# First-phase attention weights prepared on scalar and tensor engine, and w1 and w3 rounded by the scalar engine, in a four-stage transformer kernel

## The diff under test

ScalarE's scaling and summing of the 24 heads of q and k moves into the recurrence stage (nine heads in each of the last two rounds, six after the sums of |w|), and those sums move ahead of the last reciprocals. The loads of the weights are issued in that stage too. In the ternary stage ScalarE rounds w1 and w3 (add a constant, then `Sign`), scales v and makes all upper parts; GpSimd only scales 24 sums. The lower parts are made in the quantising stage: TensorE computes identity times raw less identity times upper in chunks of 512 columns, ScalarE copies them out, with the mean of the head for q and k: four chunks ahead of the stage's own work, eight behind it. The z tiles there have a buffer of their own.

```diff
 wkv_stage, SP:
                 load_ternary_weights(sp, k["tw"], *ternary_w)
+                load_weights(sp, aw, first_views(aw), source, "qkvp")
 wkv_stage, POOL:
+                pool.wait_ge(par_in, 16)
+                first_scales_pool(nc, aw, col)
 wkv_stage, ACT:
                     exps(2 * g + 1)
+                    if g >= 2:
+                        first_heads_act(act, nc, aw, 9 * (g - 2), 9 * (g - 1))
                     guess_rcp(g - 1)
+                act.wait_ge(fills, 7)
+                sum_ternary_weights(act, nc, k["tw"], z[:].rearrange("p j c -> p (j c)"), chain)
+                first_heads_act(act, nc, aw, 18, N_HEADS)
                 guess_rcp(NG - 1)
-                act.wait_ge(fills, 7)
-                act.wait_ge(pq_ready, 4 * NG)
-                sum_ternary_weights(act, nc, k["tw"], vT[:].rearrange("p h b s -> p (h b s)"), chain)
+def first_heads_act(act, nc, aw, first, last):
+    raw = first_views(aw)
+    for i in range(first, last):
+        head = Head(aw, raw, 0, i)
+        if head.first:
+            act.wait_ge(aw["scales_ready"], 4)
+            act.wait_ge(aw["arrived"][head.part], 16)
+        nc.scalar.activation(head.w, head.w, ACT.Copy, scale=head.scale, accum_out=head.sum).then_inc(aw["scaled"], 1)
+def first_uppers_act(act, nc, aw):
+    raw = first_views(aw)
     for h in range(KC):
+        if h == 0:
+            act.wait_ge(aw["arrived"]["v"], 16)
+        v = raw["v"][:, h, :]
+        nc.scalar.activation(v, v, ACT.Copy, scale=scale_col(aw, 2, h)).then_inc(aw["scaled"], 1)
+    act.wait_ge(aw["sums_ready"], 1)
+    for i in range(N_HEADS):
+        head = Head(aw, raw, 0, i)
+        nc.scalar.activation(head.of(aw["sets"][0][head.part][0][:]), head.w, ACT.Identity, bias=head.sum
+                             ).then_inc(aw["upper"], 1)
+    act.wait_ge(aw["arrived"]["p"], 16)
+    act.wait_ge(aw["scaled"], N_HEADS + KC)
+    for part in "vp":
+        nc.scalar.activation(aw["sets"][0][part][0][:], raw[part], ACT.Copy).then_inc(aw["upper"], 1)
+LOWER_COLS = 512
 ternary_ffn_stage, POOL:
-                first_weights_pool(pool, nc, aw, raw_w, k["col"])
+                pool.wait_ge(aw["scaled"], N_HEADS)
+                nc.gpsimd.tensor_scalar(aw["sums"][:], aw["sums"][:], -1.0 / D, None, ALU.mult
+                                        ).then_inc(aw["sums_ready"], 1)
 ternary_ffn_stage, DVE:
-                for n in range(2):
-                    ternary(raw13[n], n, w13q[n][:])
                 ternary(raw2[:, 0:HC - 1, :], 2, w2q[:, 0:HC - 1, :])
                 ternary(raw2[0:TAIL, HC - 1, :], 2, w2q[0:TAIL, HC - 1, :])
 ternary_ffn_stage, ACT:
-                first_weights_act(act, nc, aw, raw_w)
+                act.wait_ge(iws_ready, 1)
+                act.wait_ge(idb_ready, 3)
+                for n in range(2):
+                    nc.scalar.activation(raw13[n], raw13[n], ACT.Identity, scale=iws[:, n:n + 1],
+                                         bias=rounding[:, 0:1]).then_inc(rounded, 1)
+                for n in range(2):
+                    act.wait_ge(rounded, n + 1)
+                    nc.scalar.activation(w13q[n][:], raw13[n], ACT.Sign, bias=rounding[:, 1:2]).then_inc(w_ready, 1)
+                first_uppers_act(act, nc, aw)
 ln_quant_stage, PE:
+                def remainders(first, last):
+                    for c in range(first, last):
+                        if c >= 2:
+                            pe.wait_ge(w_taken, c - 1)
+                        w = FirstLower(aw, c)
+                        nc.tensor.matmul(w_ps[c % 2][:], ident[:], w.raw, start=True, stop=False)
+                        nc.tensor.matmul(w_ps[c % 2][:], minus_ident[:], w.upper, start=False, stop=True
+                                         ).then_inc(w_done, 1)
+                pe.wait_ge(ident_ready, 1)
+                remainders(0, AT_FIRST)
...
                     last.then_inc(zT_ready, 1)
+                remainders(AT_FIRST, N_LOWER)
 ln_quant_stage, ACT:
+                def lowers(first, last):
+                    for c in range(first, last):
+                        act.wait_ge(w_done, c + 1)
+                        w = FirstLower(aw, c)
+                        if w.sums is None:
+                            nc.scalar.activation(w.lower, w_ps[c % 2][:], ACT.Copy).then_inc(w_taken, 1)
+                            continue
+                        for a in range(LOWER_COLS // D):
+                            cols = slice(a * D, (a + 1) * D)
+                            last_head = nc.scalar.activation(w.lower[:, cols], w_ps[c % 2][:, cols], ACT.Identity,
+                                                             bias=w.sums[:, a:a + 1])
+                        last_head.then_inc(w_taken, 1)
+                lowers(0, AT_FIRST)
                 for r in range(2):
                     act_rsqrt(act, nc, k["rs0"][:], k["var"][:], k["st"][2][:], var_ready,
                               LN_BEFORE["quant"] + r + 1, chain, rs_ready)
...
+                lowers(AT_FIRST, N_LOWER)
```

More of the change, by code:

```diff
@@ L131, in build_program @@
         with ExitStack() as held:
-            work = [sb(f"w_work{i}", [P, KC * G * D], F32, held) for i in range(3)]
-            tok["tw"] = ternary_weights(tok, work, held)
+            work = [sb(f"w_work{i}", [P, KC * QC], F32, held) for i in range(3)]
+            xq8 = sb("xq8", [P, 4 * KC, TOK], BF16, held)
+            tok["tw"] = ternary_weights(tok, xq8[:].rearrange("p a t -> p (a t)").bitcast(F32), held)
+            aw = attention_weights(tok, held, work)
+            sources = phase_sources(wqT, wkT, wvT, wqxT, wkvxT, wprojT)
             stage = tok["stage_sem"] = StageSems(nc)
-            wkv_stage(tok, x, ctxT, params, (w1T, w3T, w2T))
-            aw = attention_weights(tok, held)
+            wkv_stage(tok, x, ctxT, params, (w1T, w3T, w2T), aw, sources[0])
+            aw["sets"] = [weight_set(tok, held, 0)]
             stage = tok["stage_sem"] = stage.follow()
-            sources = phase_sources(wqT, wkT, wvT, wqxT, wkvxT, wprojT)
-            ternary_ffn_stage(tok, aw, sources[0])
-            xq8 = sb("xq8", [P, 4 * KC, TOK], BF16, held)
+            ternary_ffn_stage(tok, aw)
             stage = tok["stage_sem"] = stage.follow()
-            ln_quant_stage(tok, xq8, work, aw, sources[1])
+            ln_quant_stage(tok, xq8, aw, sources[1])
             stage.follow()
@@ L186, with ternary_weights @@
 TAIL = HID - (HC - 1) * P
-def ternary_weights(k, work, stack):
-    return dict(raw13=[work[n][:, 0:KC * HID].rearrange("p (h n) -> p h n", h=KC) for n in range(2)],
-                raw2=work[2][:, 0:HC * C].rearrange("p (a n) -> p a n", a=HC),
+def ternary_weights(k, room, stack):
+    n13, n2 = KC * HID, HC * C
+    return dict(raw13=[room[:, n * n13:(n + 1) * n13].rearrange("p (h n) -> p h n", h=KC) for n in range(2)],
+                raw2=room[:, 2 * n13:2 * n13 + n2].rearrange("p (a n) -> p a n", a=HC),
                 asum=stack.enter_context(k["nc"].sbuf_tensor("asum", [P, 8], F32)),
@@ L236, in exp_of_small, with wkv_stage @@
     chain(nc.vector.scalar_tensor_tensor(y, y, 1.0, n_int.bitcast(F32), ALU.add, ALU.mult))
-def wkv_stage(k, x, ctxT, params, ternary_w):
+def wkv_stage(k, x, ctxT, params, ternary_w, aw, source):
     nc, sem, x_res, col, ident = k["nc"], k["stage_sem"], k["x_res"], k["col"], k["ident"]
@@ L579, in weight_set, with attention_weights @@
                 p=pair("wp", [P, PR, C]))
-def attention_weights(k, stack):
+def attention_weights(k, stack, work):
     nc, sem = k["nc"], k["sem"]
     return dict(
-        sets=[weight_set(k, stack, 0)],
+        first_raw=work,
         sums=stack.enter_context(nc.sbuf_tensor("w_sums", [P, N_HEADS], F32)),
@@ L622, in scale_col, with first_views, first_scales_pool @@
     return aw["scales"][:, kind * KC + h:kind * KC + h + 1]
[L625 to L640, removed]
+def first_views(aw):
+    return raw_views(aw["first_raw"])
+def first_heads_act(act, nc, aw, first, last):
[6 more added lines that the diff above has]
+        nc.scalar.activation(head.w, head.w, ACT.Copy, scale=head.scale, accum_out=head.sum).then_inc(aw["scaled"], 1)
+def first_scales_pool(nc, aw, col):
     for n, (scales, wscale) in enumerate((("sq", "wq_s"), ("sk", "wk_s"), ("sv", "wv_s"), ("sqx", "wqx_s"))):
@@ L643, in first_weights_pool @@
                                 ALU.mult).then_inc(aw["scales_ready"], 1)
[L645 to L652, removed]
-    for h in range(KC):
-        half = raw["v"][:, h, :]
-        nc.gpsimd.tensor_scalar(half, half, scale_col(aw, 2, h), None, ALU.mult).then_inc(aw["sums_ready"], 1)
@@ L656, in first_weights_pool @@
[L656 to L673, removed]
+def first_uppers_act(act, nc, aw):
+    raw = first_views(aw)
+    for h in range(KC):
+        if h == 0:
[11 more added lines that the diff above has]
+        nc.scalar.activation(aw["sets"][0][part][0][:], raw[part], ACT.Copy).then_inc(aw["upper"], 1)
@@ new lines, with __init__ @@
```

(55 more changed lines are left out.)

## The computation

```python
x = x + wkv(w, u, layernorm(x), ctx)                 # recurrence over 64 steps, 32 sequences, 256 channels
x = x + ternary_ffn(layernorm(x), w1, w2, w3)
x = x + attention(layernorm(x), ctx, ...)            # FP8-rounded inputs, self and cross attention
x = x + routed_ffn(layernorm(x), ...)

def weight_quant(w):                                 # w1, w3: 704 x 256, w2: 256 x 704
    scale = 1.0 / clip(mean(abs(w)), EPS)
    return clip(round(w * scale), -1.0, 1.0) / scale
def ternary_ffn(x, w1, w2, w3):
    h = silu(bitlinear(x, w1)) * bitlinear(x, w3)    # bitlinear: 8-bit activations, ternary weights
    return bitlinear(h, w2)
# attention, for q and k: the linear layer, then a layer norm over each head of 128
q = ln(fp8_linear(ln_out, wq, wq_scale, q_in_scale).reshape(b, s, g, hpg, d), qln_w, qln_b)
```

## Baseline

| What | Value |
|---|---|
| median of 3 runs | 1086.53 us (1085.67 to 1089.51) |
| the profiled execution | 1086.55 us, span 1084.8 us |
| busy: PE, DVE, ACT, POOL | 881.3, 863.6, 685.5, 585.0 us |
| recurrence / ternary / quantising / attention stage begin at | 0 / 77.9 / 206.1 / 259.6 us |
| PE's granted clock 81 to 136 us; 136 to 163; 163 to 190; 190 to 217; 217 to 244; 298 to 1000 | 0.50; 0.85; 1.00; 0.73; 0.56; 1.00 |
| L216, ACT pass over 128x704 f32 | 787 ns each |
| L634, ACT head of 128x128 f32 with its sum, x24 | 387 ns each, one begins 0.40 us after the other |
| L1524, PE matmul of 64 columns f32, x1024 | 128.5 us in all, 0.125 us each |
| L1432, PE matmul of 512 columns fp32r, 262.79 to 264.70 us | 4 in 1.91 us |

### Its profile

How to read it: one execution, slowest core, us unless ns; L and a number is a source line. 1 busy time by engine, 2 the same in 40 slices (tenths; PEclk the granted TensorE clock), 3 DMA queues, 4 the chain that set the end, 5 groups by cost and what they waited for, 6 DMA issues and landing times. The chain is left out here.

```text
span 1084.8 us, 21861 instructions
## 1 busy us (share of the span) xinstructions
PE 881.3 (81%) x6878; PEld 779.0 (72%) x6878; DVE 863.6 (80%) x2002; ACT 685.5 (63%) x2280; POOL 585.0 (54%) x795
## 2 busy tenths in 40 slices
PE   3730276323999999999999999999999999995738
PEld 2630143122898999989999999999999999994737
DVE  7989899786788888888988778888877777776370
ACT  3443144283888887788887777777666666663303
POOL 0009300001777876777786777777666666664025
PEclk9865589755999999999999999999999999998559
DMA  6002000102000111000102000000000000001300
GB/s 236 1 22 95 0 1 0 39 0 88 1 2 2 40 40 40 2 1 2 40 10 71 11 16 11 11 12 16 11 11 15 11 11 16 11 2 48 114 20 20
DMA packets 24287, 29.93 MB, mean 28 GB/s; under 512 B 1584, under 2 KB 19824, under 8 KB 23920
## 3 DMA queue, kind: packets, MB, share of 16 engines
q1 hardware_dynamic: 23792, 27.51, 7.8%
q0 software_dynamic: 384, 1.05, 0.3%
HBM read 25.93 MB, written 2.62 MB: 26 GB/s over the span
## 5 line engine op out<-in xcount | busy, mean ns | idle before, releaser
L1242 POOL TENSOR_TENSOR a_cat<-a_tb,a_mb 128x512 fp32r<-128x512 bf16 x128 | 148.1, 1157 | 84.0 <-DVE a_tb L1294 72.7
L1376 ACT ACTIVATE a_p<-a_kT_sc_ps,a_nmax 128x64 f32<-128x64 f32 x512 | 154.1, 313 | 57.5 <-DVE a_nmax L1275 53.2
L1270 DVE TENSOR_REDUCE a_v<-a_sq 128x6 f32<-128x774 f32 x128 | 122.6, 958 | 85.1 <-ACT a_sq L1395 84.9
L1224 POOL TENSOR_TENSOR a_r<-a_v,a_minus_half 128x6 f32<-128x6 f32 x128 | 172.4, 1347 | 21.5 <-DVE a_v L1270 20.4
L1466 PE MATMUL a_pj_ps<-wp,a_cat 128*128 128x256 f32 x1024 | 155.9, 295 | 1.8 <-POOL a_cat L1242 1.7
L1432 PE MATMUL a_qo_ps<-wq,a_xqf 128*128 128x512 f32 x512 | 151.5, 418 | 0.0
L1466 PEld LDWEIGHTS a_pj_ps<-wp,a_cat 128*128 128x128 f32 x1024 | 129.8, 189 | 18.0 <-POOL a_cat L1242 2.8
L1229 POOL TENSOR_TENSOR a_pn<-a_p,a_rsum 128x256 f32<-128x256 f32 x128 | 79.0, 618 | 98.8 <-DVE a_rsum L1333 98.4
L1524 PE MATMUL a_kT_sc_ps<-a_kT,a_qT 128*128 128x64 f32 x1024 | 128.5, 268 | 0.0
L1524 PEld LDWEIGHTS a_kT_sc_ps<-a_kT,a_qT 128*128 128x128 f32 x1024 | 124.3, 192 | 0.3 <-issue 0.3
L1316 DVE TENSOR_TENSOR a_yb<-a_qo_ps,a_ism 128x512 bf16<-128x512 f32 x128 | 88.6, 692 | 32.3 <-PE a_qo_ps L1454 32.0
(11 more groups left out here) (315 smaller groups left out, 2075.2 us busy)
## 6 DMA issues: line engine op xcount, KB each, us to landing
a_ctx<-in_ctxT SPq DMA_DIRECT2D x32, 128.0 KB, 2.2
w_work<-in_wprojT SPq DMA_DIRECT2D x3, 1024.0 KB, 5.7
x_res<-in_x SPq DMA_DIRECT2D x4, 512.0 KB, 5.5
vT<-in_ctxT SPq DMA_DIRECT2D x2, 1024.0 KB, 10.0
w_work<-in_wqxT SPq DMA_DIRECT2D x2, 1024.0 KB, 5.0
w_work<-in_wkvxT SPq DMA_DIRECT2D x4, 512.0 KB, 5.6
out_x<-x_res SPq DMA_DIRECT2D x4, 512.0 KB, 4.6
tf_work<-in_wqT SPq DMA_DIRECT2D x1, 1024.0 KB, 6.5
```

Of the source, the lines that this page charges most:

```text
L1224: nc.gpsimd.tensor_tensor(r6[:], v6[:], minus_half[:], ALU.pow).then_inc(r_ready, 1)
L1242: nc.gpsimd.tensor_tensor(cat[out8.n % 2][:], tb[:], mb[:], ALU.subtract).then_inc(cat_ready, 1)
L1270: nc.vector.tensor_reduce(v6[:], sq[:], AX.X, ALU.add).then_inc(sums_ready, 1)
L1376: nc.scalar.activation(pe_s[:, a * S:(a + 1) * S], sc_ps[:, a * S:(a + 1) * S], ACT.Exp, bias=nmax[:, a:a + 1], accum_out=psum_s[:, a:a + ...
```

## Timing with the edit

Run time went down by 2.6%.

The kernel after takes 1057.97 us (median of 4, 1057.28 to 1059.45) against 1086.18 us before: 0.9736, 95% interval 0.9714 to 0.9758, so 28.2 us or 2.6% faster.

| Stretch, us | before | after | difference |
|---|---|---|---|
| recurrence stage | 77.86 | 77.22 | -0.64 |
| ternary stage, start to first tile | 49.63 | 20.81 | -28.82 |
| ternary stage, first tile to end | 78.59 | 78.60 | +0.01 |
| quantising stage | 53.50 | 55.04 | +1.54 |
| attention stage to the end | 825.22 | 824.63 | -0.59 |

The account below looks back on a forecast made before the run. The prediction took VectorE to bound the ternary stage's prologue, with stages in series behind barriers. 28.6 us saved there less 3 us paid in the quantising stage gave 25.6 us, so 1061 us, between 1056 and 1068.

Parts of the forecast that it names:

- The main cause: Ternary stage's prologue: bound by VectorE, which GpSimd's work slows; VectorE 28.6 us earlier, near 99 us instead of 127.6.
- w1 and w3 off VectorE: Ternary stage's prologue: VectorE no longer rounds these two weights, saving 18.6 us.
- the sixteen normalisations: Ternary stage's prologue, z on VectorE: 5.3 us as in the quantising stage, where GpSimd rests, saving 5.7 us.
- w2: Ternary stage's prologue: VectorE's work on this weight takes about 3.4 us instead of 7.7, saving 4.3 us.
- ScalarE's new work: Ternary stage's prologue: four passes of about 1.4 us, 24 copies of 0.3, v and p about 4; ends near 98 us.
- Sums and heads in the recurrence: Recurrence stage: the sums and last six heads, about 8.3 us, go into a wait of 10.25 us; no cost.
- The step that was mis-sized: Quantising stage: remainder chunks cost 3 us, about 2 at the front and 1 more before the attention stage.
- four chunks: Quantising stage, ahead of the rsqrt, whose wait is 5.71 us: the fourth lands about 2 us late.
- eight chunks: Quantising stage, before the attention stage: fit its 12.06 us only if the clock rises; 1 us more.
- f32 matmul over 512 columns: Quantising stage, TensorE, part of a chunk: near 1.0 us at full clock and 2.0 at half.
- fp32r matmul: Quantising stage, TensorE, part of a chunk: 0.2 to 0.4 us.
- The strongest way to the other side: Prologue: VectorE slow otherwise, 10 us gone; quantising stage: twelve chunks alternate at half clock, 23 us lost; 1091 us; no separate chance.

## Looking back

### Why the prediction was right

The time was forecast at 1061 us in 1056 to 1068 and came out at 1058.0; the saving at 25.6 us and came out at 28.2.

- **The main cause.** The forecast put the gain into VectorE's prologue of the ternary stage and named GpSimd's work beside it as what made VectorE slow. Start to first tile went from 49.63 to 20.81 us, 28.8 us, where 28.6 was forecast. By term: w1 and w3 off VectorE 18.60 (forecast 18.6), the sixteen normalisations 5.70 (5.7), w2 4.30 (4.3), 0.2 ahead of them. With the whole change but the rounding, which stayed on VectorE, 23.4 us of it were there (the kernel took 1065.55 us); with only the rounding moved and GpSimd left as it was, 8.6 us (1076.19 us). So what made the kernel faster is first that GpSimd does nothing beside this prologue; the rounding on ScalarE adds 5.5 us. The two halves overlap (32.0 against 28.8), as both take away waits of the same passes; the move of the rounding is worth 8.6 us beside GpSimd's work, where w2 takes over the waits of w1 and w3, and 5.5 us without it. Giving GpSimd of the kernel after copies and subtractions on scratch tiles, and changing nothing else, took 20.9 us away again (1078.96 us).
- **The mechanism, beyond the forecast.** The forecast said only that GpSimd slows VectorE; the lengths show a VectorE that stands still until an instruction of GpSimd ends: a pass over 64x256 lasted 4.56 us beside a subtraction of 4.51 us, and 0.28 us alone. The Trainium skill, "SBUF — State Buffer", section "Who interferes with whom", says that the port pair that the two engines share is locked for a whole instruction and the later one fully blocks. These traces agree with it: three passes over 1,408 columns in the kernel before ended 0.75 us behind an instruction of GpSimd (alone such a pass takes 0.90 us), the one over 64x256 0.15 us behind (alone 0.28 us), and the reduction over 4,096 columns, which the same section counts among what never contends, stayed at 4.40 us beside a busy GpSimd. GpSimd waited too: its subtraction over 2,048 columns took 5.02 us where a pass of VectorE had 0.67 us to run when it began, 4.50 us elsewhere.
- **ScalarE's new work fits.** Forecast to be done near 98 us, just in time; done at 97.30, with VectorE's first tile at 98.03.
- **Sums and heads in the recurrence cost nothing.** The wait of 10.25 us shrank to 2.01 and the reciprocals started no later (67.59 us, 68.01 before).
- **The step that was mis-sized: the quantising stage, 3 us forecast, 1.5 measured.** TensorE and ScalarE make the lower parts of the weights there in twelve chunks. At the front four chunks stand ahead of ScalarE's rsqrt and were to make it 2 us late. It began 8.52 us into the stage instead of 6.99, 1.5 us later. Behind the variance, for which it waits, it came 1.9 us late, nearly as forecast; but the variance itself was ready 0.3 us earlier in the stage (6.63 instead of 6.96 us), for which no cause is shown. At the end eight chunks were to cost 1 us and cost nothing: ScalarE was done at 230.40 us, VectorE's last pass at 231.3. A chunk had been priced too high. Its f32 matmul over 512 columns was scaled from spacings of 64-column ones to 1.0 us at full clock and 2.0 at half; from one weight load to the next it took 0.66 us (227.18 to 227.84) at a granted clock of 1.00 (2.4 GHz) and 1.0 to 1.3 us near 0.50 (1.2 GHz). Its fp32r matmul, priced at 0.2 to 0.4 us, took 0.43 us (227.84 to 228.27) and 0.85 (178.27 to 179.12), about twice that. That the two errors offset each other in part is luck: a whole chunk took 1.09 us instead of 1.2, and at half clock 1.9 to 2.1 us instead of 2.4.
- **What is left**, 1.2 us, lies in the recurrence (0.64) and from the attention on (0.59). Kernels with the same recurrence differed by as much there (77.2 to 77.9 us), and kernels with the same stages from the attention on by 0.7 us (824.6 to 825.3), so no cause is claimed. With the 1.5 us that the quantising stage cost less than forecast it makes up most of the 2.9 us by which the saving between the two traces (28.5 us) exceeded the forecast.

The strongest way to the other side had VectorE slow for another reason than GpSimd, which the slowdown by scratch work on GpSimd alone rules out, and twelve chunks at half clock in which TensorE and ScalarE never overlap. The granted clock rose to full within two or three chunks each time, the two engines overlapped, and the chunks cost 1.5 us together, not 23.

### What to carry to other kernels

Before moving work off a busy VectorE, look at what GpSimd does in the same stretch: where a tensor_scalar pass is several times longer than the same shape elsewhere in the trace and ends just behind an instruction of GpSimd, the work to take away is GpSimd's: 23.4 of the 28.8 us came here with the rounding left on VectorE. Work of GpSimd that nobody waits for isn't free: 25 us of it cost 20.9. And moving half of VectorE's passes away while GpSimd stays gave less than their measured time, 8.6 instead of 18.6 us, as the passes that are left take over the waits.

### What the runs showed of the hardware that was not expected

- Even operations over 16 columns wait for a whole instruction of GpSimd: a tensor_scalar over 16 columns took 1.69 us beside a memset of 1.79 us, and a scalar_tensor_tensor with two inputs in SBUF 1.83 us beside a copy of 1.89 us, against about 0.17 us each in the kernel after. A tensor_tensor over 16 columns ran in 0.18 us beside that memset. The same section of "SBUF — State Buffer" in the Trainium skill says that an instruction with two SBUF inputs contends only with a GpSimd instruction that reads SBUF; the rows agree.
- TensorE's granted clock moved at different points of the same chunks: in the kernel after it was full from the third chunk of the quantising stage on (0.53 from 179.1 to 181.1 us, 1.00 from 181.1 to 182.7, behind two chunks in which TensorE had no pause; 0.70 over 176.6 to 184.0), with the rounding on VectorE about one chunk later (0.55 from 182.8 to 190.0 us), and there the rsqrt began 0.6 us later in the stage.
